# New on-chip addresses for the operands of a transformer layer's projections

**Profiler page.** The page is one execution under the profiler, slowest core; times in us unless marked ns, Lnnn a source line. Parts: engine busy times, 40 slices in busy tenths (PEclk is TensorE's granted clock), DMA queues, the critical chain, the costliest instruction groups (busy, mean ns, idle before and its releaser), DMA issues.

```text
span 2942.1 us, 62758 instructions
## 1 busy us (share of the span) xinstructions
PE 2914.4 (99%) x25216; PEld 2863.6 (97%) x25216; DVE 1973.0 (67%) x3621; ACT 1440.7 (49%) x4260; POOL 696.3 (24%) x968
## 2 busy tenths in 40 slices
PE   7999999999999999999999999999999999999998
PEld 7999999999999999999999999999999999999998
DVE  6766666666666676666666666666666666676666
ACT  6545455454454554544544545455454454554543
POOL 1222222222222222222222222222222222222222
PEclk9999999999999999999999999999999999999999
DMA  6221121211212112112121121121211212112110
GB/s 177 62 69 48 57 63 41 69 54 50 69 41 64 56 47 69 51 53 69 35 69 57 48 69 48 57 63 41 69 54 50 69 40 64 57 48 69 49 42 28
DMA packets 155491, 171.93 MB, mean 58 GB/s; under 512 B 18624, under 2 KB 155200, under 8 KB 155200
## 3 DMA queue, kind: packets, MB, share of 16 engines
q1 hardware_dynamic: 151952, 166.92, 19.0%
q10 hardware_dynamic: 3248, 0.99, 0.2%
HBM read 92.35 MB, written 25.17 MB: 40 GB/s over the span
## 4 chain that ended last, share of the span: by engine, by line
PE 96%; DVE 2%; ACT 1%; issue 0%; DMA 0%; POOL 0%; ACTq 0%; POOLq 0%; DVEq 0%
PE ps_work L451 48%; PE ps_rows L521 27%; PE ps_rows L451 7%; PE ps_att L463 4%; PE ps_att L472 4%; PE ps_att L483 2%; PE ps_att L487 2%; PE ps_work L563 2%; PE ps_rows L563 1%; ACT probs L709 1%; DVE w_s L876 0%; DMA stage<-in_L_gnn_wq 0%; DVE neg_max L888 0%; DVE probs L884 0%; ACT squares L724 0%
## 5 line engine op out<-in xcount | busy, mean ns | idle before, releaser
L451 PE MATMUL ps_work<-x1T,w_s 128*128 128x256 f32 x6912 | 847.2, 283 | 0.6 <-ACT h_raw L765 0.5
L451 PEld LDWEIGHTS ps_work<-x1T,w_s 128*128 128x128 f32 x6912 | 835.3, 188 | 1.0 <-ACT h_raw L765 0.7
L521 PE MATMUL ps_rows<-w_s,h 128*128 128x384 f32 x4608 | 816.4, 338 | 0.0
L521 PEld LDWEIGHTS ps_rows<-w_s,h 128*128 128x128 f32 x4608 | 795.6, 188 | 7.5
L765 ACT ACTIVATE h_raw<-ps_work,b_col 128x256 f32<-128x256 f32 x768 | 322.5, 471 | 473.8 <-PE ps_work L451 468.4
L709 ACT ACTIVATE probs<-probs,neg_max 128x128 f32<-128x128 f32 x1024 | 396.0, 388 | 239.6 <-DVE neg_max L888 239.6
L956 DVE CAST h<-h_raw 128x512 fp32r<-128x512 f32 x384 | 165.5, 431 | 302.8 <-ACT h_raw L765 302.7
L958 DVE TENSOR_TENSOR h<-h_raw,h 128x512 fp32r<-128x512 f32 x384 | 359.4, 936 | 13.2
L420 POOL TENSOR_TENSOR x_last<-x_last,rows 128x768 f32<-128x768 f32 x64 | 117.7, 1838 | 773.4 <-PE ps_att L463 773.4
L408 POOL TENSOR_SCALAR mean_sq<-sum_sq 128x1 f32<-128x1 f32 x256 | 68.2, 266 | 953.3 <-ACT squares L724 953.2
L451 PE MATMUL ps_work<-wv_s,xT 128*128 128x384 f32 x1152 | 235.3, 348 | 3.2 <-ACT qk_flat L745 2.3
(11 more groups left out here) (86 smaller groups left out, 3435.4 us busy)
## 6 DMA issues: line engine op xcount, KB each, us to landing
qk<-qk_flat SPq DMA_DIRECT2D x381, 96.0 KB, 2.4
x_in<-in_x SPq DMA_DIRECT2D x64, 384.0 KB, 3.3
x_res<-in_x SPq DMA_DIRECT2D x64, 384.0 KB, 4.0
x_last<-in_x SPq DMA_DIRECT2D x64, 384.0 KB, 3.2
out<-y SPq DMA_DIRECT2D x63, 384.0 KB, 2.5
bias<-in_adj SPq DMA_DIRECT2D x64, 128.0 KB, 3.9
qk<-qk_flat SPq DMA_DIRECT2D x127, 64.0 KB, 2.1
qk<-qk_flat SPq DMA_DIRECT2D x127, 32.0 KB, 2.0
```

The costliest lines, as they stand in the source:

```text
L451: mm = pe.matmul(ps_out, stationary(sta), moving(mov), start=(i == 0), stop=(i == n - 1))
L521: mm = pe.matmul(ps_rows[b][:, 0:d], h[:, sta, m, b * P:(b + 1) * P], w2_s[:, mov, m, :], start=(m == 0 and i == 0), stop=(m == fc - 1 and ...
```

**Starting point.**

| | before |
|---|---|
| time, median of 3 runs | 2946.45 us (2945.4 to 2946.83) |
| profiled execution, its own time | 2943.97 us |
| span of its trace | 2942.1 us |
| PE busy | 2914.4 us, 99% of the span |
| PEld (weight loads, beside PE) busy | 2863.6 us, 97% |
| DVE, ACT, POOL busy | 1973.0, 1440.7, 696.3 us |
| chain that ended last | PE 96%, DVE 2%, ACT 1% |
| granted TensorE clock | 0.999 of full speed |

**Computes.**

```python
q = split_heads(x @ wq + bq)          # x: (128, 128, 384), 8 heads of 48
k = split_heads(x @ wk + bk)
v = split_heads(x @ wv + bv)
scores = einsum('bhqd,bhkd->bhqk', q, k) * 48 ** -0.5 + adj[:, None]
ctx = einsum('bhij,bhjd->bhid', softmax(scores), v)
x1 = rmsnorm(x + (merge_heads(ctx) @ wo + bo), alpha1, gamma1)
ff = silu(x1 @ w1 + b1) @ w2 + b2     # w1: 384 x 1536, w2: 1536 x 384
x2 = rmsnorm(x1 + ff, alpha2, gamma2)
out = layernorm(x + x2)
```

**Patch.** The order of the allocations is changed, three unused buffers (`gap_a`, `gap_b`, `gap_c`: 320, 160 and 32 bytes in each partition) are put between some of them, and nothing else. No instruction, wait, transfer or shape differs. Most sizes are multiples of 512 bytes; the small columns (`bq_col`, `bk_col`, `b1_col`, `neg_half`, `neg_max`, `row_sum`, `row_inv`) are not, and so where they and the gaps stand sets where the buffers behind them begin, modulo 512.

```diff
         wq_s = sb("wq_s", [P, 2, kd, d], F32R)
         wk_s = sb("wk_s", [P, 2, kd, d], F32R)
-        wv_s = sb("wv_s", [P, 2, kd, d], F32R)
         wo_s = sb("wo_s", [P, 2, kd, d], F32R)
...
         w2_s = sb("w2_s", [P, 2, fc, d], F32R)
         stage = sb("stage", [P, STAGE_SLOTS, d])
-        bq_col = sb("bq_col", [P, kd])
-        bk_col = sb("bk_col", [P, kd])
-        b1_col = sb("b1_col", [P, fc])
         rows = sb("rows", [P, 7, d])
         ident = sb("ident", [P, P])
-        neg_half = sb("neg_half", [P, 1])
         x_in = sb("x_in", [P, PAIR, d])
         x_res = sb("x_res", [P, PAIR, d])
         x_last = sb("x_last", [P, PAIR, d])
         bias = sb("bias", [P, 2, PAIR, P])
-        xT = sb("xT", [P, 2, kd, toks], F32R)
         qk_flat = sb("qk_flat", [P, 2, kd, toks])
...
         probs = sb("probs", [P, PAIR, HEADS, P])
+        x1 = sb("x1", [P, 2, PAIR, d])
+        h_raw = sb("h_raw", [P, 2, 2 * toks])
+        y = sb("y", [P, PAIR, d])
+        squares = sb("squares", [P, d])
+        bq_col = sb("bq_col", [P, kd])
+        bk_col = sb("bk_col", [P, kd])
+        b1_col = sb("b1_col", [P, fc])
+        neg_half = sb("neg_half", [P, 1])
         neg_max = sb("neg_max", [P, PAIR, HEADS])
         row_sum = sb("row_sum", [P, PAIR, HEADS])
         row_inv = sb("row_inv", [P, PAIR, HEADS])
+        sb("gap_a", [P, 80])
+        xT = sb("xT", [P, 2, kd, toks], F32R)
+        x1T = sb("x1T", [P, 2, kd, toks], F32R)
+        sb("gap_b", [P, 40])
+        wv_s = sb("wv_s", [P, 2, kd, d], F32R)
+        sb("gap_c", [P, 8])
         ctxT = sb("ctxT", [P, PAIR, 2, kd, P], F32R)
-        x1 = sb("x1", [P, 2, PAIR, d])
-        x1T = sb("x1T", [P, 2, kd, toks], F32R)
-        h_raw = sb("h_raw", [P, 2, 2 * toks])
         h = sb("h", [P, 2, fc, toks], F32R)
-        y = sb("y", [P, PAIR, d])
-        squares = sb("squares", [P, d])
```

**Outcome.** Run time stayed within half a per cent, down by 0.41%.

The kernel takes 2934.19 us (median of 6 runs, 2932.18 to 2935.65) against 2946.55 us before: ratio 0.9959, 95% interval 0.9949 to 0.9969, 12.4 us or 0.4% faster. The profiled execution of after took 2935.65 us and is the longest of its six, the one of before took 2943.97; so the two traces account for 8.2 us of span (2942.1 to 2933.9), not for all 12.4.

What follows compares the result with a forecast made beforehand. TensorE, busy for 99% of the span, was taken to bound the kernel. Up 28 us and value 3 us made 31 us, lowered to 24 off 2946 for stalls in up: 2922 us, between 2905 and 2949.

Steps and rivals of the forecast that it cites:

- the up term: Up product, w1_s against x1T: if distance makes the difference, 108 x 4.1 ns = 0.45 us per slot, 28 us over 64.
- such stalls: Up product: part of its gap to query may be stalls at the six waits for psum, which stay; not measured apart.
- Nanoseconds saved per matmul come straight off the end: Whole kernel: TensorE is busy for 99% of the span and other engines wait for it, so matmul savings shorten the total.
- The value term: Value product, xT against wv_s: its distance goes from 352 to 160, worth 3 ns x 1152, about 3 us.
- The one long matmul: Value product: one lasts 444 ns against a median of 338; as first of nine it would explain 12 of 15 ns.
- The slower case: 28 transposes per slot, operands moved to 0 apart, lose 4 ns each: 7 us more, 2954 us; slower at 0.12.

**Why the prediction was half right.**

The direction and the place were right, and the size was twice too large: 24 us were forecast and 12.4 measured (2946.55 to 2934.19 us).

**The main cause of the gain** is the up product, w1 against the transposed activations. Its moving operand began 352 bytes behind the stationary one, modulo 512, and now begins 160 bytes behind. At 352 every up product ran at 120.0 ns from matmul to matmul, in three traces of layouts with that distance. At 160 it runs at 117.3, 118.7 or 120.0 ns. In the trace of after its mean is 118.4, and its busy time fell from 847.2 to 835.4 us: about 9 us by the pace, and 2.7 us because a wait for VectorE near its 19th matmul ended earlier. That the distance opens the faster paces was shown by moving one operand alone: the activations moved gave 2939.71 us and w1 moved gave 2939.95, against 2945.41, and in both traces the first 18 matmuls of up ran at 118.7 ns or less in 63 of 64 slots, never under 119.6 at the old distance. Either move gave about 5.6 us of the 12.4; no run shows what made the rest of the gain, which in the trace of after is a better mix of paces and that shorter wait.

**The step that failed is the size of the up term.** The prediction took the whole gap between an up matmul and a query matmul, 121.9 - 117.8 = 4.1 ns, times 6912 matmuls, as the distance's price: 28 us. The traces show 11.8. Three things were wrong with it.
- Some 0.2 us of every up product is no steady step: 13.17 us less 108 x 120.0 ns leaves 0.21 us, about 0.08 at its entry, 0.09 at its exit and 0.04 at the wait for VectorE. It was still there when nearly all products ran at 117.3 ns (12.87 us on average, less 12.67). Over 64 slots that is 13 us of the 28. The prediction named such stalls and took 7 us off the whole for them; the starts inside the product, in the trace of before, would have given their size.
- The distance only permits the fast pace. In the trace of after 17 of 64 products had 117.3 ns, 42 had 118.7 and 4 still had 120.0. With every product as short as the fast ones of that trace, up would gain about 64 x (13.17 - 12.88) = 19 us; that is more than 28 less 13, since the fast pace of 117.3 ns lies below the 117.8 of the query product that the prediction took as its aim.
- "Nanoseconds saved per matmul come straight off the end" does not hold for the first 18 of up's 108 matmuls. Up then waits for VectorE, and the wait takes up what they save: with the activations alone moved they ran at 117.3 ns rather than 119.9, and the 20th matmul still came 2.40 us after the first.

What picks the pace is known only in part. With addresses held, one useless transposition ahead of each up product put 60 of them at 117.3 ns and took 7.7 us more off the up product, in one trace. It changed the entry and ended the wait for VectorE at once, and the mix also changed, from 17, 42 and 4 products to 26, 12 and 25, when a transposition was put elsewhere in the slot.

**The value term was right**: about 3 us forecast, 2.7 measured (235.3 to 232.6), and moving wv_s alone brought its step from 176.3 to 173.2 ns. The one long matmul is the first of the nine, as the prediction supposed (median 442 ns before, the others 336 to 338).

**A cost was missed**: the output product, which the prediction left at no change because its distance did not change, went from 210.7 to 213.9 us. It follows the value product without a gap, and behind the faster value product it settles at 176.6 ns a step, not 173.4. With wv_s alone moved it did the same, and with a transposition put between the two it went back to 173 ns, though the entry behind the transposition cost as much. So what the value product gained, the next product gave back, and 0.5 us more.

**The slower case** did not come: the 128-column transpositions of the probabilities, whose operands moved from 32 bytes apart to 0, kept their step of 109 ns (busy 122.2 and 122.1 us).

The sum of the traces: up -11.8, value -2.7, output +3.2, and about +3 us in small amounts elsewhere, half of them in the first slot's scores (3.71 against 2.18 us), make the 8.1 us by which the busy time of TensorE fell. The runs of after spread over 3.5 us, and those with one operand moved over 6; a mix of paces that differs from execution to execution would do that, but the mixes of the timed executions were not seen. Why a distance of 352 bytes holds the pace down, and what picks among three paces at the entry and behind a wait, stays open; no other distances were tried, and whether 512 bytes is the length that counts was not tested.

**What to carry to other kernels.**

Where TensorE is busy all the time, compare the steps from start to start of products of equal form, inside the product, before pricing a difference: entry and exit belong to a different account. A product's pace can depend on where its two operands begin relative to each other and on what ran just before it, a wait inside the product included. What the matmuls ahead of such a wait save, the wait can take up. So price a change of addresses by the number of products that reach the better pace, and look at the product behind the one that is sped up. A gain in one slot's timeline is not yet the gain of all slots.

**What was not expected of the hardware.**

Streams of equal matmuls have a few discrete paces. For 256 columns there were 117.3, 118.7 and 120.0 ns, for 384 columns 173.3 and 176.6, at a granted clock of 0.998 to 0.999 of full speed, the higher of the two levels. An up product has one pace over its first 18 matmuls and takes one anew behind the wait at its second block, which it keeps over the other blocks to its end. The two can differ: with the activations alone moved they were 117.3 and 120.0 ns, 53 slots in a row. A hold-up of 0.15 us at that wait came just before the second one changed to 118.7.

The Trainium skill, on the page "TensorE: Matmul & The Clock Gate", section "Back-to-back issue gap", has the spacing in a stream of weight loads and matmuls set by both operations together. The runs agree that far: moving either operand alone changed the spacing of up's first 18 matmuls, from 119.9 ns to 117.3 (the moving one) or 118.6 (the stationary one).
